# Where TensorE transposes the next gated quarter in the expert loop of a decoder layer

### Which function is being tuned?

```python
def _L0_ffn_ref(x, Wr, br, Wl1, bl1, Wl2, bl2, biases_N):
    D, H, N, K = (512, 1024, 8, 2)
    scores_BSN = jnp.einsum('bsd,nd->bsn', x, Wr) + br
    w_BSN = jax.nn.softmax(scores_BSN, axis=-1)
    _, idx_BSK = jax.lax.top_k(scores_BSN + biases_N[None, None, :], K)
    ...
    h_NM2H = jnp.einsum('md,ndh->nmh', x_MD, Wl1) + bl1[:, None, :]
    a_NMH, b_NMH = (h_NM2H[..., :H], h_NM2H[..., H:])
    y_NMD = jnp.einsum('nmh,nhd->nmd', jax.nn.silu(a_NMH) * b_NMH, Wl2) + bl2[:, None, :]
    ...
    y_MD = jnp.einsum('mn,nmd->md', ew_MN, y_NMD)

x = x + _L0_attn_ref(_layernorm(x, axis=-1), ...)
x = x + _L0_xattn_ref(_layernorm(x, axis=-1), ctx_1024, ...)
x = x + _L0_ffn_ref(_layernorm(x, axis=-1), ...)
```

### Which lines change?

In each quarter, `turn_gated` of the next quarter is issued behind `down` of this one, and no longer between `up` and `down`. The same in the last step. No instruction is added or taken away, and the other engines' programs stay as they are.

```diff
@@ -2806,8 +2806,8 @@
                     for q in range(HCH):
                         n = (q + 2) // HCH
                         up(*ahead(st, q, 2), (k + n) % 2)
+                        down(st, q, k % 2)
                         turn_gated(*ahead(st, q, 1))
-                        down(st, q, k % 2)
 
                 def last_step(st, i, k):
 
```

### What does the profiler show before the change?

The page is one execution under the profiler, slowest core; times in us unless marked ns, Lnnn a source line. Parts: engine busy times, 40 slices in busy tenths (PEclk is TensorE's granted clock), DMA queues, the critical chain, the costliest instruction groups (busy, mean ns, idle before and its releaser), DMA issues. The chain is left out here.

```text
span 1697.4 us, 34485 instructions
## 1 busy us (share of the span) xinstructions
PE 1643.4 (97%) x10879; PEld 1328.2 (78%) x10879; DVE 1069.8 (63%) x1892; ACT 751.6 (44%) x1364; POOL 749.9 (44%) x848
## 2 busy tenths in 40 slices
PE   9998999999999998999999999899999999999997
PEld 8886787888777776777777777678888888888876
DVE  6554566565566656977978987755464646436654
ACT  4334344344434425666655765524342424224542
POOL 3101433333333315898888866442451515215451
PEclk9999999999999997999999998999999999999999
DMA  8657666676676759887677775347655546346784
GB/s 250 212 213 216 184 194 171 192 202 194 178 202 194 180 160 184 195 189 179 164 166 183 167 167 181 103 114 249 200 161 160 179 139 212 105 147 204 232 261 108
DMA packets 192257, 309.52 MB, mean 182 GB/s; under 512 B 22248, under 2 KB 143800, under 8 KB 184192
## 3 DMA queue, kind: packets, MB, share of 16 engines
q1 hardware_dynamic: 172624, 227.16, 48.1%
q0 software_dynamic: 14768, 46.27, 11.2%
q10 hardware_dynamic: 4752, 34.61, 5.4%
HBM read 224.30 MB, written 83.66 MB: 181 GB/s over the span
## 5 line engine op out<-in xcount | busy, mean ns | idle before, releaser
L2190 ACT ACTIVATE a_prob<-a_st_bank 125x448 f32<-125x448 f32 x384 | 189.9, 544 | 150.0 <-PE a_st_bank L2012 142.6
L2302 DVE TENSOR_REDUCE part_max<-a_s_bank 112x1 f32<-112x500 f32 (+1 forms) x368 | 225.1, 670 | 38.5 <-PE a_s_bank L1989 27.7
L3045 DVE TENSOR_TENSOR e_u_sb<-o_or_u_bank,e_b_row 128x512 f32<-128x512 f32 x134 | 92.4, 689 | 224.5 <-PE o_or_u_bank L2782 222.9
L2780 PE MATMUL o_or_u_bank<-e_w_hi,e_xT_hi 128*128 128x512 f32 x520 | 207.3, 399 | 0.9 <-DVE e_w_lo L3038 0.4
L2782 PE MATMUL o_or_u_bank<-e_w_hi,e_xT_lo 128*128 128x512 f32 x520 | 204.4, 393 | 0.0
L2781 PE MATMUL o_or_u_bank<-e_w_lo,e_xT_hi 128*128 128x512 f32 x520 | 203.9, 392 | 0.0
L2862 ACT ACTIVATE e_g_hi<-e_g_bank 128x256 fp32r<-128x256 f32 x133 | 51.1, 384 | 341.1 <-PE e_g_bank L2789 341.1
L2962 POOL DMA_INDIRECT out<-l_rows,e_y_row x33 | 53.2, 1613 | 285.2 <-DVE l_rows L3088 144.9
L1830 POOL TENSOR_TENSOR a_part_sum<-a_prob 125x448 f32<-125x448 f32 x128 | 146.3, 1148 | 20.7 <-ACT a_prob L2190 20.4
L1047 POOL TENSOR_TENSOR m_prob_sum<-m_prob 112x224 f32<-112x224 f32 x128 | 93.7, 737 | 136.6 <-ACT m_prob L1289 128.5
L2938 POOL TENSOR_TENSOR e_w_lo<-e_w_raw,e_w_hi 128x1024 fp32r<-128x1024 f32 x28 | 102.5, 3671 | 49.0 <-ACT e_w_hi L2872 49.0
(11 more groups left out here) (449 smaller groups left out, 4308.3 us busy)
## 6 DMA issues: line engine op xcount, KB each, us to landing
e_w_raw<-L_ffn_Wl SPq DMA_DIRECT2D x96, 512.0 KB, 8.1
e_b_row<-L_ffn_bl ACTq DMA_DIRECT2D x33, 1024.0 KB, 5.3
m_c_in<-ctx POOLq DMA_DIRECT2D x12, 1000.0 KB, 6.2
v<-m_cv SPq DMA_DIRECT2D x48, 224.0 KB
a_v_sb<-v SPq DMA_DIRECT2D x32, 336.0 KB
m_q_st<-q SPq DMA_DIRECT2D x93, 112.0 KB, 3.1
m_k_st<-k SPq DMA_DIRECT2D x93, 112.0 KB, 3.1
first<-k SPq DMA_DIRECT2D x24, 375.0 KB, 5.5
```

The source lines that it names most:

```text
L2190: act.activation(prob[s % 2][:, hh, 2 * u:2 * u + 2, :], st_bank[n % SB][0:CR, 0:2 * S].rearrange("p (e q) -> p e q", e=2), ACT.Exp).then_ ...
L2302: dve.tensor_reduce(out, scores, AX.X, ALU.max).then_inc(s_free, 1)
L2780: pe.matmul(out, xT_hi[:, slot, k, :], w_h, start=(k == 0), stop=False)
```

### What were the times without the change?

| | |
|---|---|
| median of 3 runs | 1697.34 us (1697.21 to 1701.4) |
| span of the profiled execution | 1697.4 us |
| TensorE matmuls busy | 1643.4 us, 97% of the span |
| VectorE / ScalarE / GpSimd busy | 1069.8 / 751.6 / 749.9 us |
| `down` matmuls L2799 to L2801 | 264 of each, two for each quarter and part |
| split of a new expert's first weights on VectorE, L3038 | 28 in all, median 2284 ns |
| TensorE waits in the expert loop from 1150 us on | 0.8 us for a row fetch, 0.4 us for L3038 |
| longest TensorE wait at the head of the stage | 2.6 us before L2769, at 1116.62 us |

### What did the forecast say?

The prediction took TensorE to bound the expert stage. Its terms, 18.2 for changes of expert, 1.4 head, 2.0 last step, less 1 for adjoining transposes, sum to 20.6 us; it predicted 1717 us, range 1708 to 1724.

### Faster or slower?

Slower: a run takes 2.1% more time than it did.

The changed kernel takes 1735.83 us (median of 4 runs, 1734.88 to 1739.79) where the kernel before took 1699.37 us beside it: a ratio of 1.0206, 95% interval 1.0189 to 1.0222, or 36 us slower. That is outside the range given, and about 1.8 times the 20.6 us that the forecast adds up to.

What follows compares the result with a forecast made beforehand.

Steps and rivals of the forecast that it cites:

- TensorE bounds the stage and only new waits can move the end: Expert stage: TensorE's matmuls start back to back, so only new waits of TensorE can move the end; no work is removed.
- an ordinary step hides the delay: Ordinary step: transposes come about 1.46 us later, but gated parts are ready well inside the following 2.8 us of first products.
- the chain of gated high part, weight split, gate, VectorE's split and row split: Step before another expert: waits of 1.46, about 0.75 and perhaps 0.4 us, 2.6 us per change, 18.2 us for seven.
- VectorE's routing work at the start of the stage costs 1.4 us: Head of the stage: the first late transposes hold up VectorE's routing work, on which TensorE already waits: 1.4 us.
- the last step costs 2.0 us: Last step: the two late gated chains are no longer covered by products, 2.0 us together.
- transposes that adjoin give back 1 us: Once a step, transposes of gated and of input rows now adjoin, which may give back about 1 us.
- The sum: Whole kernel: 18.2 + 1.4 + 2.0 - 1 = 20.6 us slower, predicted as 1717 us.
- The way to an outcome that is not slower: Changing steps: something other than transposes releases the chain, so it doesn't move; about 1699 us; chances faster 0.03, same 0.07.

### Why was the prediction wrong in size?

**The cause of the measured 36 us.** Transposes that come 1.46 us later moved two chains in every change of expert. The weight and row splits reached TensorE late (about 17.4 us in all). And the fetch of the next input rows, one step on, fell beside a 1 MB bias load and landed too late (14.9 us). The first step, the last step and a lower clock behind the first cost 5.5 us. Taking the causes away one by one shows it. The expert stage took 642.7 us in the changed kernel; 627.8 us with the bias load issued half a step later; 622.3 us with the old order in the first and last step as well, so that only the split chain was left; and 604.9 us before the change, 37.8 us less than in the changed kernel. The same three kernels in ratios to the kernel before: 1.0206, 1.0140, 1.0101. By these ratios the shares are about 17, 11 and 7 us. The stage of the changed kernel comes from the slowest of its runs, so that 11 us is the safer figure for the fetch. The 7 us is less sure than the other two, as the intervals of 1.0140 and 1.0101 overlap.

**Step: TensorE bounds the stage and only new waits can move the end. Right, but for the clock.** The instructions and their cost stayed, TensorE's waits grew. At two of them TensorE also ran at its lower clock for some 3 us.

**Step: an ordinary step hides the delay. Right.** It went from about 17.92 to 17.96 us.

**Step: in a step before another expert, the chain of gated high part, weight split, gate, VectorE's split and row split hangs on the transposes and moves with them, 2.6 us for each of seven changes, 18.2 us. Right, also in size.** The waits were 1.5, 0.76 and 0.35 us where 1.46, 0.75 and 0.4 were forecast. (The second, 1.46 less 0.68 us of slack, is 0.78.) The changing step grew from 18.28 to 19.70 us, and the one behind it, with the fetch made harmless by the later bias load, from 17.92 to 19.02: 2.5 us for a change, 17.6 us in all. That the splits hang on the transposes through ScalarE's order was shown by moving ScalarE's split ahead of the gated copy. These waits disappeared, most waits for the fetch with them, and the stage fell by 19.7 us, although one new wait of some 1.5 us in each change, for the fourth weight split, came in.

**The step that failed: the chain was followed to TensorE's matmuls in the next step, and not to GpSimd, whose second-weight splits follow ScalarE's and stand in front of the scatter and the next row fetch.** The forecast had no term for it. The fetch had 5.85 us until its transposes in the kernel before and took 5.6 us. It showed as a wait in only one of the seven changes, of 0.8 us. That row stood in the list of waits of the kernel before, and the forecast passed over it. With the change, the issue of the fetch and its deadline moved together (2.8 and 2.55 us later, counted from the start of the changing step), so by these figures the order on GpSimd alone would have cost about nothing. But the bias load, which hangs on the late gate of the next step, no longer had its 3.4 us of lead. It was issued 2.25 us ahead of the fetch, and the fetch took 7.5 us. Seven waits followed, 12.5 us. With the load issued later, the fetch took 3.8 us at the same place in GpSimd's order, its waits fell to 0.3 us and the stage fell by 14.9 us; in the kernel before, the same move gave a ratio of 1.0003. With the fetch issued ahead of the scatter instead, which brought it 1.8 us earlier and to within 0.4 us of the bias load, it took 8.1 us, and 2.8 us of its waits remained. So both the collision and the small slack were needed, and the collision is what made the time. How the 14.9 us divide between the 12.5 us of waits and other things was not separated. One part is seen: at the longest of these waits TensorE's clock went to its lower level for some 3 us.

The Trainium skill, "DMA: Bandwidth & Descriptors", section "Queues, rings and completion order", states that each DMA engine goes round the queue rows for which it has work, a packet at a time, so that a transfer shares each engine with whatever else is queued. The trace agrees in direction: the fetch took 3.8 us with the load moved away and 7.5 us beside it.

**Step: VectorE's routing work at the start of the stage costs 1.4 us. Right as far as it went.** The first step went from 24.1 to 25.5 us. The next took another 1.6 us, at a lower clock, for which the forecast had no term. Whether the late transposes bring that about is open: it came in all four kernels with the new order in the first step and in one of the four with the old.

**Step: the last step costs 2.0 us. Right in size.** Its two waits are 2.0 us in the list of waits; the last two steps together grew by 2.4 us, from 30.1 to 32.5.

**Step: transposes that adjoin give back 1 us. Wrong, and small.** Their starts lie 0.22 us apart, where the gated transposes in front of products took 0.13; an ordinary step got 0.04 us longer, not shorter.

**The sum.** 1697.3 and 20.6 us make 1717.9, where 1717 was forecast; the difference bears on nothing.

**The way to an outcome that is not slower** asked for a chain that is released by something other than the transposes. It was not so. The direction was right, the size wrong by the missing term.

### What carries over to other kernels?

A delay on an engine that is off the critical path is followed along every engine that works in order behind it, into the next step, down to the transfers that it issues. Compare each transfer's time to landing with the time until its user starts, also where no wait or only a single short one is shown: 0.3 us of slack at a place that comes seven times was the warning here. And look at which other transfers move with it, since a time to landing read from the old trace holds only beside the old neighbours.

### What did the runs show of the hardware?

**VectorE and GpSimd take turns on subtractions of SBUF tensors.** A split on VectorE that takes 2.28 us took 4.49 us when it began behind one of GpSimd's second-weight splits, and only then. It goes the other way too: a GpSimd split that takes 2.6 us by itself took 3.9 us when it began 0.66 us behind one of VectorE's, in the kernel before as well. The Trainium skill, "SBUF — State Buffer", section "SBUF: two separate sides", calls the port pair that both use an exclusive lock, held for the whole instruction, also for a VectorE operation with two SBUF inputs beside a GpSimd operation that reads SBUF. The trace agrees, in the kernel with ScalarE's weight split moved ahead: GpSimd's split ended at 1437.09, VectorE's 2.2 us later, and GpSimd's next one 2.3 us after that.

**The clock fell behind some waits and not behind others of like length.** TensorE's granted clock behind the wait at the start of the stage, in the changed kernel (a stretch, its length, busy time of each engine, then PEclk, DMA share and GB/s):

```profile
1123.00:1125.00 2.00, 2.00 (x6) 1.60 (x5) 0.00 (x0) 0.00 (x0) 1.61 (x2) 0.50 0.30 18
```

0.50 is the lower of the two levels, 1.2 instead of 2.4 GHz, and matmuls start 0.43 us apart there instead of 0.23. In the changed kernel it fell at gaps of 3.97 us and 2.73 us from the start of one matmul to the next. The other three kernels with the new order in the first step had gaps of 3.8 to 4.0 us there, and it fell in each. With the old order in the first and last step alone it fell at 3.06 and 2.71 us. It did not fall at 2.96 us in the kernel before, at 2.96 us with the later bias load and the old order in the first and last step, nor at 3.15 us in the kernel before with the later bias load. Length alone does not order these cases, and the runs don't show what decides them.
